# A graph kernel's edge tiles: 128 rows instead of 125, and one engine that begins all edge stores

## The chip, the cores and the metric

The kernel runs on one core of a Trainium2 chip. A core has five engines with an instruction queue each: TensorE (PE), VectorE (DVE), ScalarE (ACT), GpSimd (POOL) and SyncE (SP), and 16 DMA engines. Transfers are begun by SyncE and ScalarE (two hardware queues, q1 and q10 in the profile) and by GpSimd (a software queue, q0, for the gathers and scatters by index). The metric is device microseconds of one execution, median of three.

## What is computed

Four graph layers over 50000 nodes of 128 features and 12500 edges, each with a layer norm, a relu and a residual before and after. The layers are three GATv2 convolutions, a GCN, three hops of a weighted neighbour sum, and a gated sum of eight GCN-like heads.

```python
edge_index = jnp.stack([src, dst])
h = jnp.maximum(_layernorm(x), 0.0)
x = x + gat3(h, edge_index, edge_attr_32)      # three gatv2 layers
h = jnp.maximum(_layernorm(x), 0.0)
x = x + gcn(h, edge_index)
h = jnp.maximum(_layernorm(x), 0.0)
x = x + hops(h, src, dst, edge_weight)         # mean of x and three spmm
h = jnp.maximum(_layernorm(x), 0.0)
x = x + gated_heads(h, edge_index)

# one gatv2 layer
e = leaky_relu(xl[src] + xr[dst] + edge_attr @ We, 0.2)
ex = exp(e @ att - segment_max[dst])
out = segment_sum(ex / denom[dst] * xl[src], dst) + b
```

Edges come sorted by `dst`.

## The kernel before

Nodes without incoming edges need no neighbour sums, so a dense part goes over all nodes (`dense_first` and `dense_last`, 79 steps of up to 640 nodes as tiles of 128 rows), and the graph part works on edges alone. A table of records per edge (48 words in `records_d`, in order of dst) holds row numbers of what to gather, weights and the 32 edge attributes; `dense_first` makes it beside its own work. The kernel passes through stages, and a barrier of all engines ends each one (`phase`).

In the graph part an edge is a row. `P = 125` rows lie on the partitions of a tile, `T = 4` tiles are a chunk of `CH = 500` edges, and 25 chunks make the 12500 edges. `rows_of` views a chunk in DRAM as partition, tile, 128 words, so one edge transfer has 125 x 4 rows of 512 bytes. Buffers come in `SLOTS = 5` sets; chunk c uses set c mod 5.

A stage is written as a program for each engine. `chunk_steps(engine, K, lag, body)` runs steps n = 0, 1, ...; in step n, `stage(d)` gives chunk n - d, or nothing where there is none. So the order of the pieces in `body` is the order in the engine's queue. An engine passes on in order: a wait for a semaphore holds all behind it.

- `flags` (stages flags_d, flags_j, flags_3): builds rows of flags across all partitions. Per chunk a record load, a VectorE product with a diagonal, a TensorE matmul with ones, a ScalarE copy. SyncE waits for `s_diag >= i * SLOTS` before each load of round i, that is for the whole of the round before.
- `gat` (three layers): SyncE loads records (L686), GpSimd gathers rows (L724, eight gathers per chunk in layer 0 and four after it), TensorE transposes them and each tile's attributes (`ps_ea`, L767), ScalarE copies (`eat`, L831), matmuls, three scans on VectorE for segment maximum, denominator and sum, and SyncE's store of the row result `gat_out` (L698). Layer 0 also stores the gathered node rows into `x_src` and `x_dst` (L692, L693).
- `gcn_messages` (msg): SyncE loads the records and `x_src`, `x_dst`; VectorE adds the gathered layer result (L1111), makes layer-norm factors; ScalarE does twelve activations (L1080) into `h`, copies (L1089, L1090), and begins five stores: `self_src`, `self_dst` of the chunk two back (L1055, L1056), `gcn_sum` from the single buffer `urow` (L1060), and `x_src`, `x_dst` (L1071, L1072).
- `gcn_update` (upd): SyncE loads records, `x_src`, `x_dst`, `self_src`, `self_dst`; GpSimd gathers `gcn_sum`; VectorE adds (L1280, L1259), TensorE multiplies, ScalarE makes `h` in a single buffer and begins three stores (`x_src`, `x_dst`, `h_dst`).
- `hop` (three): record load, four gathers, product and scan, one row store begun by ScalarE out of a single buffer.
- `gate_messages`: eight gathers and eight scatters per chunk on GpSimd.
- `spread_back`: three VectorE operations over all edges, between the layers.

`hold` adds one to a semaphore that nothing waits for, after certain waits.

## Times and the profile before

| what | us |
|---|---|
| median of three | 6252.48 (6247.83 to 6256.85) |
| the profiled execution | 6248.64, of which the span is 6246.9 |

Stages of the profiled execution, by start and end in microseconds of its span:

| stage | from | to | length |
|---|---|---|---|
| ranks of edges | 25.7 | 394.7 | 369.0 |
| dense_first, with the records | 405.3 | 1591.1 | 1185.8 |
| flags_d | 1591.1 | 1665.4 | 74.3 |
| GATv2 layer 0 | 1669.9 | 2142.7 | 472.8 |
| spread back (one of four) | 2142.7 | 2182.9 | 40.2 |
| GATv2 layer 1 | 2182.9 | 2471.1 | 288.2 |
| GCN messages | 2840.1 | 3328.5 | 488.4 |
| GCN update | 3368.7 | 3850.0 | 481.3 |
| flags_j | 3850.0 | 3896.2 | 46.2 |
| first hop | 3896.2 | 4065.2 | 169.0 |
| gate messages | 4458.2 | 5093.1 | 634.9 |
| dense_last | 5093.1 | 6246.9 | 1153.8 |

Left out are GATv2 layer 2 (284.5), the other hops (170.1 and 172.1), flags_3 (50.8), the other spreads and the constants. "Busy" is the time in which an engine executed; in rows a busy share is over the stretch named. The DMA share is the mean over the core's 16 DMA engines. In a timeline row the first number is the start, the second the duration, and the bracket at the end says how long the engine was idle before, and what ended that. `x12` means that twelve like instructions are taken together. `SPq` and `ACTq` are the queues of these engines beginning a transfer.

### The profile page before, as it was taken

How to read it: one execution, taken by the hardware profiler on the slowest of the kernel's cores; microseconds unless marked ns; L12 is line 12 of the kernel's file. 1: busy time of each engine (PE TensorE's matmuls, PEld its weight loads, DVE VectorE, ACT ScalarE, POOL GpSimd, SP SyncE). 2: the span in 40 equal slices, each digit the busy share in tenths (PEclk: the TensorE clock that was granted, in tenths of full speed). 3: DMA queues.
4: the chain of work that ended last, by engine and by line, in shares of the span. 5: the costliest groups of instructions: out<-in, count | busy, mean ns of one | idle time of the engine just before them, and what ended most of it. 6: DMA issues, size and time to landing. Idle time of an engine off the chain costs nothing. (4 is left out here: it accounts for less than half of the span.)

```text
span 6246.9 us, 55836 instructions
## 1 busy us (share of the span) xinstructions
PE 3291.6 (53%) x11094; PEld 1838.3 (29%) x11094; DVE 3993.7 (64%) x13613; ACT 2273.2 (36%) x4534; POOL 2595.5 (42%) x2150
## 2 busy tenths in 40 slices
PE   4754444444366476771111322333232259999998
PEld 1224444444133243340111221222122223333332
DVE  6988888888466667774334223443454448888888
ACT  2335555555366344342331111000232324444443
POOL 3556666666265152532221221777488840000000
PEclk9975555555577688885555555555555569999999
DMA  2002222222233121223432443344333322222221
GB/s 91 1 26 76 69 76 69 74 71 66 56 78 80 43 55 43 51 49 93 116 112 72 114 114 72 81 78 76 72 80 78 79 72 71 71 71 71 71 71 48
DMA packets 640012, 446.77 MB, mean 72 GB/s; under 512 B 272244, under 2 KB 581599, under 8 KB 639315
## 3 DMA queue, kind: packets, MB, share of 16 engines
q1 hardware_dynamic: 366522, 250.97, 13.9%
q0 software_dynamic: 134272, 121.82, 9.0%
q10 hardware_dynamic: 138875, 70.41, 4.0%
q8 instruction: 93, 1.52, 0.1%
q14 instruction: 250, 2.05, 0.1%
HBM read 236.13 MB, written 210.61 MB: 72 GB/s over the span
## 5 line engine op out<-in xcount | busy, mean ns | idle before, releaser
L1895 PE MATMUL last_ps_z<-k_w,last_at 128*128 128x512 f32 (+1 forms) x1580 | 881.2, 640 | 0.0
L1950 DVE SCALAR_TENSOR_TENSOR last_res<-last_z,last_gate,last_res 128x128 f32<-128x128 f32 x2765 | 775.7, 347 | 47.3 <-issue 3.0
L1918 ACT ACTIVATE last_z<-last_ps_z 128x1024 f32<-128x1024 f32 (+1 forms) x395 | 404.9, 1025 | 663.4 <-PE last_ps_z L1896 663.4
L1870 POOL DMA_DIRECT2D out<-last_res x79 | 42.7, 541 | 1108.5 <-DVEq L1953 1108.5
L724 POOL DMA_INDIRECT gat_g<-gat_out,gat_rec x200 | 269.4, 1347 | 396.7 <-DMA gat_rec<-records_d 264.2
L724 POOL DMA_INDIRECT gat_g<-in_x,gat_rec x200 | 251.4, 1257 | 269.8 <-issue 171.3
L1802 PE MATMUL first_ps_t<-k_ident,first_row 128*128 128x128 f32 (+1 forms) x395 | 104.3, 429 | 485.5 <-ACTq L1759 485.5
L1190 POOL DMA_INDIRECT upd_g<-gcn_sum,upd_rec x100 | 120.9, 1209 | 447.9 <-DMA upd_rec<-records_d 410.2
L1896 PE MATMUL last_ps_z<-k_b3s,k_onesb 3*128 3x512 bf16 (+1 forms) x790 | 304.0, 385 | 0.0
L1443 POOL DMA_INDIRECT gate_g<-hops_sum,gate_rec x200 | 243.8, 1219 | 129.7 <-DMA gate_rec<-records_d 72.7
L1322 POOL DMA_INDIRECT hop_g<-hop,hop_rec x200 | 245.7, 1228 | 94.7 <-issue 58.8
L1431 POOL DMA_INDIRECT node_rows<-gate_row,gate_rec x200 | 259.6, 1298 | 61.0 <-issue 60.3
L391 POOL DMA_INDIRECT first_recinf<-node_info,first_recidx x200 | 254.0, 1270 | 68.1 <-issue 67.8
L1895 PEld LDWEIGHTS last_ps_z<-k_w,last_at 128*128 128x128 f32 (+1 forms) x1580 | 233.6, 187 | 161.4 <-issue 161.3
L1010 POOL DMA_INDIRECT msg_g<-gat_out,msg_rec x100 | 121.0, 1210 | 384.9 <-DVEq L1116 203.5
L400 POOL DMA_INDIRECT records_d<-first_rec,first_recpos x100 | 119.4, 1194 | 316.7 <-DVEq L489 281.6
L1896 PEld LDWEIGHTS last_ps_z<-k_b3s,k_onesb 3*128 3x128 bf16 (+1 forms) x790 | 71.7, 91 | 600.8 <-issue 600.8
L1465 PE MATMUL gate_ps_m<-k_ident,gate_msg 125*128 125x125 f32 x100 | 27.4, 429 | 390.8 <-DVEq L1559 390.8
L1824 PE MATMUL first_ps_y<-k_w,first_ht 128*128 128x128 f32 (+1 forms) x790 | 195.5, 434 | 64.9 <-ACT first_ht L1773 64.9
L1802 PEld LDWEIGHTS first_ps_t<-k_ident,first_row 128*128 128x128 f32 (+1 forms) x395 | 73.0, 219 | 508.5 <-ACTq L1759 508.5
L1280 DVE TENSOR_TENSOR upd_vv<-upd_vv,upd_g 125x512 f32<-125x512 f32 x25 | 17.3, 693 | 313.8 <-DMA upd_vv<-self_dst 290.8
L1206 PE MATMUL upd_ps_s<-k_ident,upd_vv 125*128 125x125 f32 x100 | 42.9, 429 | 330.6 <-DVEq L1283 330.6
(381 smaller groups left out, 9759.6 us busy)
## 6 DMA issues: line engine op xcount, KB each, us to landing
node_rows<-first_row SPq DMA_DIRECT2D x78, 660.0 KB
last_row<-node_rows SPq DMA_DIRECT2D x78, 660.0 KB
first_x<-in_x SPq DMA_DIRECT2D x78, 320.0 KB
out<-last_res POOLq DMA_DIRECT2D x78, 320.0 KB
gat_out<-gat_orow SPq DMA_DIRECT2D x75, 250.0 KB
hop<-hop_orow ACTq DMA_DIRECT2D x50, 250.0 KB
gat_rec<-records_d SPq DMA_DIRECT2D x75, 93.8 KB
rank_keyb_src<-in_src SPq DMA_DIRECT2D x1, 6250.0 KB, 18.2
```

The source lines that it names most:

```text
L391: nc.gpsimd.indirect_dma_start(R.inf[:, n, t, :], None, K.info[:, :], bass.IndirectOffsetOnAxis(ap=R.idx[:, n, t:t + 1], axis=0)).then_inc ...
L724: nc.gpsimd.indirect_dma_start(g[w][:, k * T + t, :], None, src[:, :], bass.IndirectOffsetOnAxis(ap=rec[w][:].bitcast(I32)[:, t, word:word ...
L1010: nc.gpsimd.indirect_dma_start(g[w][:, t, :], None, K.tab[2][:, :], bass.IndirectOffsetOnAxis(ap=rec[w][:].bitcast(I32)[:, t, R_RHO:R_RHO ...
L1322: nc.gpsimd.indirect_dma_start(g[u][:, t, :], None, source[:, :], bass.IndirectOffsetOnAxis(ap=rec[u][:].bitcast(I32)[:, t, word:word + 1] ...
L1431: nc.gpsimd.indirect_dma_start(K.rows[:, :], bass.IndirectOffsetOnAxis(ap=rec[w][:].bitcast(I32)[:, t, word:word + 1], axis=0), row[w][:, ...
L1443: nc.gpsimd.indirect_dma_start(g[w][:, k * T + t, :], None, K.taba[:, :], bass.IndirectOffsetOnAxis(ap=rec[w][:].bitcast(I32)[:, t, word:w ...
L1802: last = nc.tensor.transpose(ps_t3[:, t, 0:q], row[w][0:q, t, D:2 * D], K.ident[0:q, 0:q])
L1824: last = nc.tensor.matmul(ps_y[0:q, t, :], ht1[:, t, 0:q], K.w1[:], start=True, stop=True)
L1895: nc.tensor.matmul(ps_z[b][0:q, hs, :], at_[w][:, t, 0:q], K.w3[:, hs, :], start=True, stop=False)
L1896: last = nc.tensor.matmul(ps_z[b][0:q, hs, :], K.onesb[0:3, 0:q], K.b3s[:, hs, :], start=False, stop=True)
L1918: nc.scalar.activation(z[w][0:q, t], ps_z[b][0:q], ACT.Relu).then_inc(s.zread[b], 1)
L1950: nc.vector.scalar_tensor_tensor(out=res[w][0:q, t, :], in0=z[w][0:q, t, k, :], scalar=gate[w][0:q, t, k:k + 1], in1=before, op0=ALU.mult, ...
```

## The change

Edges are padded to `EP = 12800`, with `P = 128`, `CH = 512`, so that there are still 100 tiles and 25 chunks and as many instructions of each kind per chunk. The pad edges have node number N in the rank stage, and link to row EP, the row of zeros. The ranks' loads and the last record's attribute load come in two pieces, since the inputs have 12500 rows.

All edge stores go to SyncE: the stores of chunk n-4 stand in its list ahead of the loads of chunk n. `urow`, `h` of the update and `orow` of the hops get a buffer per slot. The matmuls' small result `ps_den` has a bank of its own. `hold` goes. The flags' loads wait for the chunk five back only.

`flags_d` also transposes each chunk's attributes (four transposes, one ScalarE copy, one store into `edge_attr_t`, 32 x 12800), and the three GATv2 layers load a 32x512 piece of it in place of four transposes and one ScalarE copy.

```diff
-P = 125
+P = 128
...
@@ flags: SyncE @@
+            def send(c):
+                sp.wait_ge(s.s_cp, c + 1)
+                sp.dma_start(ea[:, c * CH:(c + 1) * CH],
+                             eat[c % SLOTS][:].rearrange("p t e -> p (t e)")).then_inc(s.sent[c % SLOTS], 16)
+
             for i in peeled(sp, K.NI):
                 for u in range(SLOTS):
 
-                    sp.wait_ge(s.s_diag, i * SLOTS)
-                    hold(sp, s)
+                    if i:
+                        sp.wait_ge(s.s_diag, cnt(i - 1, u) + 1)
+                        sp.wait_ge(s.s_ps, cnt(i - 1, u) + 1)
                     sp.dma_start(rec[u][:], rows_of(table, i * (SLOTS * CH) + u * CH)).then_inc(s.rec[u], 16)
+                    if ea is not None and cnt(i, u) >= LAG:
+                        send(cnt(i, u) - LAG)
@@ flags: TensorE, then ScalarE @@
+                    if ea is not None:
+                        pe.wait_ge(s.rec[u], (i + 1) * 16)
+                        for t in range(T):
+                            last = nc.tensor.transpose(ps_ea[:, t, :], rec[u][:, t, R_EA:R_EA + 32], K.ident[:])
...
+                    if ea is not None:
+                        act.wait_ge(s.sent[u], 16 * i)
+                        nc.scalar.copy(eat[u][:], ps_ea[:])
@@ gat: SyncE, TensorE @@
                         sp.wait_ge(s.s_xp, c - SLOTS + 1)
-                        hold(sp, s)
+                        sp.wait_ge(s.s_e, c - SLOTS + 1)
+                        sp.wait_ge(s.gat[w], turn(c, w) * (16 * NG * T))
                     sp.dma_start(rec[w][:], rows_of(K.recd, at)).then_inc(s.rec[w], 16)
+                    sp.dma_start(eat[w][:], K.eat[:, at:at + CH]).then_inc(s.eal[w], 16)
...
-                        last = nc.tensor.transpose(ps_ea[:, t, :], rec[w][:, t, R_EA:R_EA + 32], K.ident[0:P, 0:P])
...
-                    nc.scalar.copy(eat[:], ps_ea[:])
@@ gcn_messages: SyncE @@
+                if c := stage(4):
+                    c, w, at = c
+                    sp.wait_ge(s.s_x1, c + 1)
+                    sp.dma_start(rows_of(K.xs, at), x[w][:, 0:T, :]).then_inc(s.stx[w], 16)
+                    sp.dma_start(rows_of(K.xd, at), x[w][:, T:2 * T, :]).then_inc(s.stx[w], 16)
+                    sp.wait_ge(s.s_h, c + 1)
+                    sp.dma_start(rows_of(K.vs, at), h[w][:, T:2 * T, :]).then_inc(s.sv[w], 16)
+                    sp.dma_start(rows_of(K.vd, at), h[w][:, 2 * T:3 * T, :]).then_inc(s.sv[w], 16)
+                    sp.wait_ge(s.s_row, c + 1)
+                    sp.dma_start(rows_of(K.tabu, at), urow[w][:]).then_inc(s.st[w], 16)
                 if c := stage(0):
                     c, w, at = c
@@ gcn_messages: ScalarE @@
-                if c2:
-                    c, w, at = c2
-                    act.wait_ge(s.s_h, c + 1)
-                    act.dma_start(rows_of(K.vs, at), h[w][:, T:2 * T, :]).then_inc(s.sv[w], 16)
-                    act.dma_start(rows_of(K.vd, at), h[w][:, 2 * T:3 * T, :]).then_inc(s.sv[w], 16)
-                if c3:
-                    c, w, at = c3
-                    act.wait_ge(s.s_row, c + 1)
-                    act.dma_start(rows_of(K.tabu, at), urow[:]).then_inc(s.s_st, 16)
...
-                    act.dma_start(rows_of(K.xs, at), x[w][:, 0:T, :]).then_inc(s.stx[w], 16)
-                    act.dma_start(rows_of(K.xd, at), x[w][:, T:2 * T, :]).then_inc(s.stx[w], 16)
...
-                    act.wait_ge(s.s_st, 16 * c)
-                    nc.scalar.copy(urow[:], ps_u[:])
+                    act.wait_ge(s.st[w], 16 * turn(c, w))
+                    nc.scalar.copy(urow[w][:], ps_u[:])
@@ gcn_update: SyncE (ScalarE loses the same stores) @@
+                if c := stage(4):
+                    c, w, at = c
+                    sp.wait_ge(s.s_x2, c + 1)
+                    sp.dma_start(rows_of(K.xs, at), x[w][:, 0:T, :]).then_inc(s.stx[w], 16)
+                    sp.dma_start(rows_of(K.xd, at), x[w][:, T:2 * T, :]).then_inc(s.stx[w], 16)
+                    sp.wait_ge(s.s_h, c + 1)
+                    sp.dma_start(rows_of(K.h2, at), h[w][:]).then_inc(s.sth[w], 16)
@@ hop: SyncE @@
+                if c := stage(4):
+                    c, w, at = c
+                    sp.wait_ge(s.s_row, c + 1)
+                    sp.dma_start(rows_of(out, at), orow[w][:]).then_inc(s.st[w], 16)
```

How instructions stand in two engines' queues shows what moves. ScalarE in the messages stage, one chunk's round, before (`msg_h` is the activations' result, `msg_urow` the row copy, `k_hd` the copy of the scan):

```order
L1071 DMA x_src<-msg_x 125x4x128
L1072 DMA x_dst<-msg_x 125x4x128
L1080 ACTIVATE msg_h<-msg_x,msg_sh,msg_sc 125x128 x12
L1089 COPY msg_urow<-msg_ps_u 125x512
L1090 COPY k_hd<-msg_us 128x500
L1055 DMA self_src<-msg_h 125x4x128
L1056 DMA self_dst<-msg_h 125x4x128
L1060 DMA gcn_sum<-msg_urow 125x4x128
L1066 COPY msg_hc<-k_hd 128x500
L1070 ACTIVATE msg_lnsd<-msg_lnvar 125x8
```

The same round after the change:

```order
L1099 ACTIVATE msg_h<-msg_x,msg_sh,msg_sc 128x128 x12
L1108 COPY msg_urow<-msg_ps_u 128x512
L1109 COPY k_hd<-msg_us 128x512
L1087 COPY msg_hc<-k_hd 128x512
L1091 ACTIVATE msg_lnsd<-msg_lnvar 128x8
```

The five stores have left ScalarE's queue; nothing else in it has moved. SyncE in the update stage, one step, before:

```order
L1171 DMA upd_rec<-records_d 125x4x48
L1172 DMA upd_x<-x_src 125x4x128
L1173 DMA upd_x<-x_dst 125x4x128
L1174 DMA upd_vv<-self_src 125x4x128
L1175 DMA upd_vv<-self_dst 125x4x128
```

And after:

```order
L1181 DMA x_src<-upd_x 128x4x128
L1182 DMA x_dst<-upd_x 128x4x128
L1184 DMA h_dst<-upd_h 128x4x128
L1191 DMA upd_rec<-records_d 128x4x48
L1192 DMA upd_x<-x_src 128x4x128
L1193 DMA upd_x<-x_dst 128x4x128
L1194 DMA upd_vv<-self_src 128x4x128
L1195 DMA upd_vv<-self_dst 128x4x128
```

The three stores belong to the chunk four back and stand ahead of the loads.

## Rows read from the trace of the kernel before

**Rows 1.** Table by stage: start:end, length, busy us of engines, PEclk, DMA share, GB/s.

```profile
1591.10:1665.40 74.30, 25.33 (x50) 3.31 (x50) 31.73 (x50) 26.34 (x50) 0.00 (x0) 0.50 0.16 33
1669.90:2142.70 472.80, 296.62 (x1050) 171.81 (x1050) 278.50 (x828) 279.91 (x520) 251.45 (x200) 0.72 0.29 74
...
2840.10:3328.50 488.40, 79.83 (x300) 62.10 (x300) 152.29 (x726) 164.79 (x401) 121.01 (x100) 0.50 0.40 110
3368.70:3850.00 481.30, 140.38 (x600) 124.50 (x600) 136.65 (x375) 60.69 (x150) 120.92 (x100) 0.54 0.41 112
3896.20:4065.20 169.00, 57.80 (x200) 40.65 (x200) 65.21 (x101) 14.65 (x25) 122.78 (x100) 0.50 0.35 78
4458.20:5093.10 634.90, 178.00 (x800) 163.80 (x800) 303.73 (x1176) 189.44 (x475) 503.36 (x400) 0.50 0.32 78
```

**Rows 2.** DMA queues in the GCN messages stage: packets, MB, share of 16 engines.

```profile
q10 hardware_dynamic: 63125, 32.00, 22.0%
q1 hardware_dynamic: 37875, 15.20, 11.2%
```

**Rows 3.** DMA, 3274 to 3281 us, stores alone: busy tenths, packets.

```profile
DMA  3333333333333333333333333333333333333333
...
DMA packets 1499, 0.76 MB, mean 109 GB/s; under 512 B 15, under 2 KB 1499, under 8 KB 1499
```

**Rows 4.** DMA, 5500 to 5514.6 us, one load of 128 rows: busy tenths, queue.

```profile
DMA  0991000059658983000000000000000000000009
...
q1 hardware_dynamic: 144, 0.68, 15.7%
```

**Rows 5.** DMA issues by line: duration ns min/median/max, first and last start.

```profile
L1072 ACTq DMA_DIRECT2D x_dst<-msg_x x25: 1230/4220/4920, 2861.2 to 3304.6; - x25
...
L1643 SPq DMA_DIRECT2D first_x<-in_x x79: 328/367/1702, 405.4 to 1534.1; - x79
```

**Rows 6.** ScalarE in the messages stage, in time: start us, us, what.

```profile
3022.14 4.72 ACT L1080 ACTIVATE msg_h<-msg_x,msg_sh,msg_sc 125x128 f32<-125x128 f32 x12 [6.41 <-issue]
```

**Rows 7.** First additions of the two GCN stages by line: first and last start.

```profile
L1111 DVE TENSOR_TENSOR msg_x<-msg_x,msg_g x25: 691/692/694, 2856.3 to 3289.7; 125x512 f32<-125x512 f32 x25
...
L1280 DVE TENSOR_TENSOR upd_vv<-upd_vv,upd_g x25: 691/693/694, 3383.4 to 3827.5; 125x512 f32<-125x512 f32 x25
```

**Rows 8.** GATv2 layer 0, all engines, in time: start us, us, what.

```profile
1926.25 1.64 DVE L611 BATCH_NORM_STATS2 gat_lnst<-gat_g 125x6 f32<-125x128 f32 x8 [7.78 <-DMA gat_g<-in_x,gat_rec]
...
1936.52 0.59 ACT L848 COPY gat_orow<-gat_ps_o 125x512 f32<-125x512 f32 x1 [0.15 <-issue]
...
1937.55 0.72 SPq L686 DMA_DIRECT2D gat_rec<-records_d  x1
...
1939.77 1.64 DVE L611 BATCH_NORM_STATS2 gat_lnst<-gat_g 125x6 f32<-125x128 f32 x8
...
1944.32 1.54 POOL L724 DMA_INDIRECT gat_g<-in_x,gat_rec  x1 [8.58 <-PE gat_ps_ea L767]
...
1955.49 1.21 POOL L724 DMA_INDIRECT gat_g<-in_x,gat_rec  x1 [0.30 <-issue]
...
1960.74 0.49 DVE L611 BATCH_NORM_STATS2 gat_lnst<-gat_g 125x6 f32<-125x128 f32 x2 [7.42 <-DMA gat_g<-in_x,gat_rec]
```

**Rows 9.** VectorE at the end of the update stage, in time.

```profile
3829.45 1.22 DVE L1259 TENSOR_TENSOR upd_x<-upd_x,upd_ps_y 125x1024 f32<-125x1024 f32 x1
...
3836.72 1.22 DVE L1259 TENSOR_TENSOR upd_x<-upd_x,upd_ps_y 125x1024 f32<-125x1024 f32 x1 [3.20 <-PE upd_ps_y L1215]
```

**Rows 10.** GATv2 layer 1, early and late stretch, columns of rows 1.

```profile
2207.00:2240.00 33.00, 27.43 (x79) 13.16 (x78) 19.71 (x32) 9.95 (x18) 17.96 (x15) 0.73 0.16 35
2250.00:2431.00 181.00, 155.24 (x721) 89.87 (x719) 153.73 (x267) 99.84 (x171) 99.97 (x72) 0.99 0.30 63
```

**Rows 11.** The page's group of TensorE transposes in the gate stage.

```profile
L1465 PE MATMUL gate_ps_m<-k_ident,gate_msg 125*128 125x125 f32 x100 | 27.4, 429 | 390.8 <-DVEq L1559 390.8
```

**Rows 12.** VectorE groups in the stage flags_3: busy us, mean ns, idle before.

```profile
L568 DVE TENSOR_TENSOR flags_diag<-k_identb,flags_rec 125x500 bf16<-125x500 bf16 x25 | 17.0, 679 | 38.8 <-DMA flags_rec<-records_d 22.9 <-PE flags_ps_ps L579 15.8
```

More of the change, by code:

```diff
@@ L44, in phase @@
 def phase(nc, at, names, slots=(), each=SLOTS):
-    one = {name: nc.alloc_semaphore(f"{at}_{name}") for name in ("s_held", *names)}
+    one = {name: nc.alloc_semaphore(f"{at}_{name}") for name in names}
     many = {name: [nc.alloc_semaphore(f"{at}_{name}{u}") for u in range(each)] for name in slots}
@@ L645, in gat @@
     NG = 2 if first_layer else 1
-    with phase(nc, f"gat{l}", names, ["rec", "gat", "keep"]) as (block, s):
+    with phase(nc, f"gat{l}", names, ["rec", "eal", "gat", "keep"]) as (block, s):
         rec = [s.sb(f"rec{u}", [P, T, REC]) for u in range(SLOTS)]
@@ L653, in gat @@
         hst = [s.sb(f"hst{u}", [D, T, P]) for u in range(SLOTS)]
-        eat = s.sb("eat", [32, T, P])
+        eat = [s.sb(f"eat{u}", [32, CH]) for u in range(SLOTS)]
         er, el = s.sb("er", [D, CH]), s.sb("el", [D, CH])
@@ L1300, in hop @@
         ac = s.sb("ac", [D, CH])
-        orow = s.sb("orow", [P, T, D])
+        orow = [s.sb(f"orow{u}", [P, T, D]) for u in range(SLOTS)]
         ps_m, ps_o = s.ps("m", [D, T, P]), s.ps("o", [P, T, D])
@@ L1305, in _, with body @@
         def _(sp):
-            def loads(i, u):
-                if again(i):
-                    sp.wait_ge(s.s_m, cnt(i - 1, u) + 1)
-                    hold(sp, s)
-                sp.dma_start(rec[u][:], rows_of(K.recj, i * (SLOTS * CH) + u * CH)).then_inc(s.rec[u], 16)
-            ahead(sp, K, loads)
+            def body(n, u, stage):
+                if c := stage(4):
+                    c, w, at = c
+                    sp.wait_ge(s.s_row, c + 1)
+                    sp.dma_start(rows_of(out, at), orow[w][:]).then_inc(s.st[w], 16)
+                if c := stage(0):
+                    c, w, at = c
+                    if again_chunk(n):
+                        sp.wait_ge(s.s_m, c - SLOTS + 1)
+                    sp.dma_start(rec[w][:], rows_of(K.recj, at)).then_inc(s.rec[w], 16)
+            chunk_steps(sp, K, 4, body)
+            for u in range(SLOTS):
+                sp.wait_ge(s.st[u], 16 * K.NI)
         @block.gpsimd
```

196 lines of the change are left out of this document (90 added, 106 removed).

## The prediction

> **What bounds the kernel now.** I read the profile as a table by stage, then, stage by stage, which wait ends last. The table [rows 1] gives each stage its length, the busy time of each engine, TensorE's granted clock and the DMA share. In most stages one engine nearly fills its steps: in the gate stage GpSimd has 400 gathers and scatters of 503.36/400 = 1.26 us, and with the 0.30 us of issue that stands between two of them [rows 8] that is 16 x 1.56 = 24.9 of the 25.1 us of a chunk (634.9 less its ends, over 25). Two stages are different: the GCN messages (488.4 us) and the GCN update (481.3 us) have every engine under 35% busy and a DMA share of just .40 and .41 at 110 and 112 GB/s. They look idle and are not.
>
> The packet counts tell why. In the messages stage SyncE's and ScalarE's queues have 37875 + 63125 packets [rows 2], that is 25 chunks x 8 transfers x 505: 500 rows of data and 5 packets more for each transfer. In the last stage one load of 128 rows has 144 packets, 128 + 16 [rows 4]. I read the extra packets as one completion per DMA engine: a transfer of 125 rows uses 5 engines of 16, one of 128 rows all 16. Two rows agree. While ScalarE's queue alone is busy, 1499 packets pass in 7 us, 214 per us, and all that time the share stands at three tenths [rows 3]; while the 128-row load runs, it stands at nine tenths [rows 4]. And the queues' shares sum to 22.0 + 11.2 = 33.2%, 5.3 of 16 engines [rows 2]. So five engines are full and eleven idle. The chunk's 8 x 505 = 4040 packets over the period of 18.06 us (one addition of chunk's rows to the next, (3289.7 - 2856.3)/24 [rows 7]) are 224 per us, close to the 214 of one queue alone. The update's period is (3827.5 - 3383.4)/24 = 18.5 us [rows 7], with eight transfers as well.
>
> The issuing engines feel it: ScalarE's begin of a store takes 4.22 us in the median, where SyncE's of a 128-row load takes 0.367 [rows 5].
>
> **The change part by part.** All is summed against the profiled execution, 6248.64 us with a span of 6246.9, which is 3.8 below the median of 6252.48.
>
> Messages. With 128 rows a transfer spreads over 16 engines. The DMA work itself, share times length over 25 chunks, is .40 x 488.4/25 = 7.8 us when spread evenly, 8.0 with 2.4% more rows. The engines' own busy times per chunk are 164.79/25 = 6.6 (ScalarE) and 152.29/25 = 6.1 (VectorE) [rows 1]; they are partly in series, since the twelve activations (4.72 us [rows 6]) wait for VectorE's scale and the scan waits for ScalarE's copies, so the period from these lies between 6.6 and 12.7; the five store issues between two rounds of activations go from ScalarE and with them the largest piece of the gap. A third loop is new: SyncE now begins chunk n-4's stores, the last of which waits for the row copy, before it loads chunk n. From record load to the addition I count C = 2 (load) + 4 gathers x 1.51 (a gather of 1.21 and the 0.30 gap) + 4 (landing, below) = about 12 us. The row copy lies two periods and some 6 us of activations and copies behind the addition (4.72 [rows 6] and two copies of 0.6 as the one in [rows 8]), so 4P >= 2P + 6 + C, or P >= 9. I take **9.3**. The ends of the stage, 488.4 - 24 x 18.06 = 55.0, are filled with the same transfers; I scale them to 37. New length 24 x 9.3 + 37 = 260: **-228**. Bounds for P: 8.0 and 12.7, that is -259 and -146.
>
> Update. The transfers would allow .41 x 481.3/25 = 7.9, 8.1 with more rows. The step behind it is a recurrence on VectorE and TensorE: while transfers no longer hold it, at the end of the stage, one addition follows another after 3836.72 - 3829.45 = 7.27 us, the second ending a wait for TensorE [rows 9]; 7.4 with more rows. I take P = **8.1**, and 34 for the ends (481.3 - 24 x 18.5 = 37): 228, **-253**. The stores that leave ScalarE's queue for SyncE's cost 8 issues x 0.37 = 3.0 us of SyncE per chunk, less than P. The bounds: 7.4 (-270) and 12 (-159), if SyncE's order (a store of chunk n-4 waited for ahead of every load of n) binds as above.
>
> A 256 KB transfer is priced by the Trainium skill, page "DMA: Bandwidth & Descriptors", section "Anatomy of one DMA", at 2.0 us + bytes/436e3. By it the update's 2.2 MB per chunk (112 GB/s over 481.3 us and 25 chunks) would need 4.9 us of transfer and P would be the recurrence's 7.4, 17 us less than I sum. The trace speaks for slower transfers of 512-byte rows: 1499 packets in 7 us on five engines [rows 3] are some 110 GB/s, 350 on sixteen.
>
> GATv2 layer 0. Here the period is that of a loop over two chunks: from one late normalization to the next, 1960.74 - 1926.25 = 34.5 us [rows 8]. It is made of 10.3 to the row copy (1936.52), 1.0 to the record load's issue (1937.55), 6.8 to the first gather (1944.32: the row names a TensorE transpose as releaser, but the one asked for is five chunks old; what came last is the record load, behind the row store on the same five engines), 12.4 for eight gathers to 1956.70, and 4.0 for the landing. With sixteen engines I take the third down to half, 3.4, and the landing to 2.7; the ScalarE copy of 0.6 that goes is worth half of itself. That leaves 10.0 + 1.0 + 3.4 + 12.4 + 2.7 = 29.5, 14.75 us per chunk, where a chunk whose gathers are in time took 13.5 (1926.25 to 1939.77). 34.5/2 - 14.75 = 2.5, on 21 chunks 52, and a little at the ends: **-55**. If the shorter record load hides behind something else, -20; if the 13.5 is nearly reached, -80.
>
> GATv2 layers 1 and 2. VectorE fills the step of 9.53 us (181/19 [rows 10]); the four transposes and one ScalarE copy taken away lie beside it. 2.4% more columns on each VectorE operation are +0.2 a chunk, less a shorter tail: **+3** each. The row load of transposed attributes costs SyncE 0.4 us per chunk, hidden.
>
> Flags. flags_d takes 74.3 us, with TensorE busy 25.33 of them at a clock of .50, in a ring without double buffers: VectorE writes a diagonal, TensorE multiplies it, and each waits for the other [rows 1]. Four transposes, a ScalarE copy of 0.6 us and a store are added in each chunk. Transposes at that clock took 27.4/100 = 0.27 us each [rows 11], four 1.1 us; the copy adds 0.5 beside them. In series they make 1.6, and I take +1.3 x 25 = **+32** (0 if hidden, 60 with the added wait for the record load). The two other flag stages lose a stall at each fifth chunk: 22.9 us of DMA waits in flags_3 [rows 12], of which 10 stay for the first load: **-10**, and -6 for its sister with smaller records.
>
> The rest. Four spread-backs, some 40 us each in the table of stages, are VectorE's alone over 12500, now 12800 columns: 160 x .024 = **+4**; the ranks, half of it hidden, **+4**. Hops are 122.78 us of gathers in 169.0; of the rest the store's landing on five engines is a part: -2.5 x 3 = **-7.5**. The gate stage stays GpSimd's: **-3** for its ends. A gather of 128 rows may cost GpSimd 2.4% more: 1.21 x .024 x 900 gathers = at most +26; I take none, as a gather's 1.21 hardly varies, and keep +26 for the range. The dense stages are untouched.
>
> Sum: -228 - 253 - 55 + 6 + 32 - 16 + 8 - 7.5 - 3 = **-516.5**, so 6248.64 - 516.5 = **5732**.
>
> **The rivals.** (A) As above.
>
> (B) The width is right, but SyncE's single queue in order takes its place: a load of n waits behind a store that waits for VectorE's or ScalarE's result of n-4. Then P is about 12 in both stages: 24 x (2.7 + 3.9) = +158, **5890**. For it: SyncE's list holds eight transfers per chunk, three or four with waits ahead of them. Against it: the results are four chunks old when asked for.
>
> (C) TensorE's clock. In 33 us early in GATv2 layer 1 the granted clock was .73, a mean of its levels of 1.2 and 2.4 GHz, with 27.43/79 = 0.35 us of TensorE per instruction; later it was .99 with 155.24/721 = 0.22 [rows 10]. Four transposes fewer per chunk, 34 instead of 38, may leave the engine longer at the lower level: 34 x 0.35 = 11.8 us against a step of 9.6, +2.2, on half of 50 chunks +55: **5787**. Against it: nearly all of TensorE's work stays, and the early stretch had gaps that the later one has not.
>
> (D) Slower than before. The 214 to 224 packets per us might not be five engines' rate but that of one shared place, the memory's port or the generation of descriptors. Then a chunk has 4096/224 = 18.3 us of transfers in both stages however many engines are used: messages +6 and update -5 (24 x 0.24 and 24 x -0.2), no gain in layer 0, and what is added stays: +32 - 16 + 8 + 6 - 3 = +27; with +10 for gathers, +38: **6287**. It decides if the packet rate stays below 226 per us. Against it: the share stands at five engines' worth, and one queue reaches nearly what two do.
>
> That the change doesn't do what it says: a transfer of 128 rows that still took five engines would look like (D), and [rows 4] shows one that took sixteen.
>
> **How the numbers follow.** A .67, B .16, C .12, D .05. The forecast is A's 5732. The low end takes A with the low bounds of the update, layer 0 and the messages, 17 + 25 + 31, which already are not likely all at once: 5659, rounded to 5655. The high end takes in C and most of the way to B, with +26 for gathers: 5870. About 0.2% is what a measurement of this kernel can tell from no change; A, B and C lie all beyond it, so faster .95, within .01, slower .04.
>
> **What would show it.** In the changed kernel: 16 packets over the data for each transfer, 8 x 528 = 4224 packets a chunk; DMA share above .8 in both GCN stages; issues of 0.3 to 0.5 us; periods of the additions of 9.3 and 8.1; flags_d near 106 us; layer 0 near 418; layers 1 and 2 near 290. (B) would show as SyncE's loads issued long after their buffers were free and a DMA share of .6; (C) as a clock near .5 to .7 in layer 1's whole length; (D) as a share of .4 with sixteen trailing packets. I would be wrong above all if small-row transfers on sixteen engines didn't reach three times the rate of five.

## The result and the profile after

| | median us | span of the profiled run |
|---|---|---|
| before | 6254.66 (6247.83 to 6260.81) | 6246.9 |
| after | 5582.35 (5579.56 to 5589.26) | 5577.6 |

The ratio is 0.8927, with a 95% interval of 0.8916 to 0.8938. The forecast was 5732 with a range from 5655: the way was right, but between the two profiled executions the gain was 669 us and not 517, and the time lies below the range.

By stage, from the start of one to the start of the next in the two profiled executions:

| stage | before | after | change | forecast |
|---|---|---|---|---|
| ranks | 369.0 | 375.3 | +6 | +4 |
| dense_first, with the records | 1185.9 | 1136.6 | -49 | 0 |
| flags_d | 78.7 | 100.4 | +22 | +32 |
| GATv2 layer 0 | 472.9 | 388.3 | -85 | -55 |
| layers 1 and 2 | 572.9 | 577.4 | +5 | +6 |
| GCN messages | 488.5 | 281.2 | -207 | -228 |
| GCN update | 481.3 | 270.4 | -211 | -253 |
| flags_j and flags_3 | 97.0 | 82.3 | -15 | -16 |
| three hops | 511.2 | 465.3 | -46 | -7.5 |
| gate messages | 634.9 | 541.1 | -94 | -3 |
| spreads | 164.5 | 168.0 | +3 | +4 |
| dense_last | 1153.8 | 1154.7 | +1 | 0 |

Two groups of stages missed, in opposite ways. Four stages with many gathers on GpSimd gained some 210 us more than forecast (dense_first 49, layer 0 30, hops 38, gate 91). The two GCN stages gained 63 us less.

The table of windows of the kernel after, columns as in rows 1: dense_first, flags_d, layer 0, layer 1, messages, update, hop 1, gate.

```profile
411.90:1548.00 1136.10, 550.35 (x2370) 490.99 (x2370) 927.02 (x4394) 638.67 (x1606) 625.64 (x558) 0.50 0.24 74
1548.40:1644.20 95.80, 45.48 (x147) 18.06 (x150) 32.33 (x50) 38.30 (x75) 0.00 (x0) 0.50 0.21 43
1648.50:2036.80 388.30, 255.32 (x950) 149.18 (x950) 280.61 (x828) 271.50 (x495) 208.28 (x200) 0.80 0.37 96
...
2078.00:2368.00 290.00, 229.23 (x850) 127.00 (x850) 206.82 (x353) 120.96 (x200) 108.05 (x100) 0.83 0.37 60
2741.50:3022.60 281.10, 81.52 (x300) 53.64 (x300) 150.29 (x726) 166.57 (x401) 94.89 (x100) 0.50 0.92 196
3063.60:3333.90 270.30, 128.14 (x600) 117.57 (x600) 136.07 (x375) 60.93 (x150) 100.55 (x100) 0.63 0.93 204
...
3375.40:3529.00 153.60, 57.71 (x208) 37.24 (x208) 67.12 (x107) 14.64 (x25) 105.15 (x111) 0.50 0.42 91
...
3881.80:4422.00 540.20, 179.15 (x800) 161.22 (x800) 303.86 (x1176) 189.94 (x475) 405.69 (x400) 0.52 0.36 92
```

Against [rows 1], two columns speak. In the gate stage's row GpSimd has the same 400 operations in 405.69 us where it had 503.36. In the messages and update rows the DMA share is .92 and .93 where it was .40 and .41: the DMA engines are full again, at 196 and 204 GB/s.

The DMA queues in the messages stage after, the answer to [rows 2]:

```profile
q1 hardware_dynamic: 105600, 48.35, 60.5%
q0 software_dynamic: 3200, 6.56, 30.9%
```

105600 packets are 25 x 8 x (512 + 16), as forecast: sixteen packets behind the data of each transfer. The hardware queue's share is 0.605 x 281.1/25 = 6.8 us of a chunk. The second line is the surprise: the gathers take 0.309 x 281.1/25 = 3.5 us of a chunk, for 6.56 MB. In the messages stage of the kernel before, the same queue stood at

```profile
q0 software_dynamic: 8000, 6.52, 6.6%
```

which is 0.066 x 488.4/25 = 1.3 us of a chunk.

GpSimd's gathers and the additions whose starts give the period, by line, in the kernel after:

```profile
L1456 POOL DMA_INDIRECT gate_g<-hops_sum,gate_rec x200: 938/944/1915, 3884.2 to 4368.8; - x100
...
L1126 DVE TENSOR_TENSOR msg_x<-msg_x,msg_g x25: 691/693/694, 2757.9 to 3002.0; 128x512 f32<-128x512 f32 x25
...
L1293 DVE TENSOR_TENSOR upd_vv<-upd_vv,upd_g x25: 691/693/721, 3078.9 to 3314.7; 128x512 f32<-128x512 f32 x25
```

A gather takes GpSimd 944 ns where the 1.21 us of [rows 8] stood. The periods are (3002.0 - 2757.9)/24 = 10.17 us and (3314.7 - 3078.9)/24 = 9.82, against 18.06 and 18.5 from [rows 7] and forecasts of 9.3 and 8.1.

So two questions: what made the gathers shorter on GpSimd, and what makes their transfers long in the GCN stages? Of the runs below, rows126, rows127, msg_direct and gate_pad are single executions; the others are medians of four or eight.

### The profile page after: what moved, and what is told of

The parts are those of the page before. It is cut to its first block and busy times, and to the rows that moved or that the text cites. A ratio compares the mean times of both kernels' runs of the same rounds, so it can differ in the third digit from the quotient of the medians.

```text
span 5577.6 us, 54547 instructions
## 1 busy us (share of the span) xinstructions
PE 3261.7 (58%) x10889; PEld 1795.3 (32%) x10894; DVE 3961.9 (71%) x13617; ACT 2262.3 (41%) x4484; POOL 2175.2 (39%) x2150
## 3 DMA queue, kind: packets, MB, share of 16 engines
q8 instruction: 91, 1.49, 0.1%
## 5 line engine op out<-in xcount | busy, mean ns | idle before, releaser
L749 POOL DMA_INDIRECT gat_g<-gat_out,gat_rec x200 | 214.2, 1071 | 446.6 <-DMA gat_rec<-records_d 397.9
L749 POOL DMA_INDIRECT gat_g<-in_x,gat_rec x200 | 208.3, 1041 | 257.0 <-DMA gat_rec<-records_d 201.7
L1341 POOL DMA_INDIRECT hop_g<-hop,hop_rec x200 | 198.3, 991 | 127.0 <-DMA hop_rec<-records_j 73.1
L1456 POOL DMA_INDIRECT gate_g<-hops_sum,gate_rec x200 | 193.5, 967 | 116.8 <-issue 60.3
L1445 POOL DMA_INDIRECT node_rows<-gate_row,gate_rec x200 | 212.2, 1061 | 61.0 <-issue 60.7
L395 POOL DMA_INDIRECT first_recinf<-node_info,first_recidx x200 | 191.0, 955 | 80.4 <-issue 54.2
L1355 ACT COPY hop_orow<-hop_ps_o 128x512 f32<-128x512 f32 x75 | 43.9, 585 | 418.9 <-PE hop_ps_o L1370 418.9
L1818 PE MATMUL first_ps_t<-k_ident,first_h 128*128 128x128 f32 (+1 forms) x395 | 104.5, 430 | 179.2 <-ACTq L1768 179.2
L314 POOL TENSOR_SCALAR rank_ohpt_src<-rank_pbi_src,k_part 98x128 f32<-98x128 int32 x100 | 124.9, 1249 | 206.1 <-DVE rank_pbi_src L265 204.4
L1833 PEld LDWEIGHTS first_ps_y<-k_w,first_ht 128*128 128x128 f32 (+1 forms) x790 | 175.8, 329 | 68.2 <-ACT first_ht L1782 67.6
```

What stands on the lines that cost most here:

```text
L314: nc.gpsimd.tensor_scalar(ohpt[k, b][:], pbi[k, b][:], K.part[0:K.NP, :], None, ALU.is_equal).then_inc(s.by_name[f"down_{k}"], 1)
L395: nc.gpsimd.indirect_dma_start(R.inf[:, n, t, :], None, K.info[:, :], bass.IndirectOffsetOnAxis(ap=R.idx[:, n, t:t + 1], axis=0)).then_inc ...
L749: nc.gpsimd.indirect_dma_start(g[w][:, k * T + t, :], None, src[:, :], bass.IndirectOffsetOnAxis(ap=rec[w][:].bitcast(I32)[:, t, word:word ...
L1341: nc.gpsimd.indirect_dma_start(g[u][:, t, :], None, source[:, :], bass.IndirectOffsetOnAxis(ap=rec[u][:].bitcast(I32)[:, t, word:word + 1] ...
L1445: nc.gpsimd.indirect_dma_start(K.rows[:, :], bass.IndirectOffsetOnAxis(ap=rec[w][:].bitcast(I32)[:, t, word:word + 1], axis=0), row[w][:, ...
L1456: nc.gpsimd.indirect_dma_start(g[w][:, k * T + t, :], None, K.taba[:, :], bass.IndirectOffsetOnAxis(ap=rec[w][:].bitcast(I32)[:, t, word:w ...
```

## Experiments: the width, the place of the stores

**rows125.** The changed program with the old width: are the stores' place, the buffers, the moved transposes worth anything?

```diff
-P = 128
+P = 125
```

(The pieces that only padding needs go with it.)

> The changed program with tiles of 125 rows again (25 chunks of 500 edges, no padding); SyncE begins the stores, buffers per slot, attributes transposed once. Theory 1, the width is all: transfers go back to five engines, the messages and update stages take 485 to 500 us each with periods near 18.1 and 18.5 us, GpSimd's gathers go back from 0.94 to 1.21 us, gate stage near 635 us; total 6230 to 6280. Rival, the place of the stores carries a good part: messages and update stay under 450 us each and the total is under 6150.

Measured: 6260.61 us, ratio to the kernel before 1.0018 [1.0007, 1.0029]. Messages take 486 us and the update 499, with periods of 17.87 and 19.02; the gate stage 631. The whole gain is the width's; the rest of the change costs some 10 us by itself: flags_d +21 and the update +21, less the flags' stalls and a few us in most other stages, 31 us in sum.

```profile
2851.00:3337.00 486.00, 86.97 (x300) 63.60 (x300) 149.46 (x726) 166.84 (x401) 120.97 (x100) 0.50 0.40 111
3378.00:3877.00 499.00, 141.32 (x600) 125.20 (x600) 135.06 (x375) 60.67 (x150) 122.72 (x100) 0.55 0.42 108
```

These windows of messages and update in rows125 have the share and the GB/s of [rows 1], with all eight transfers now in one queue instead of two: five engines are the limit, not a queue.

**stores_act.** The other way round: 128 rows, with ScalarE beginning the stores of messages, update and hops again.

```diff
-                    sp.dma_start(rows_of(K.xs, at), x[w][:, 0:T, :]).then_inc(s.stx[w], 16)
-                    sp.dma_start(rows_of(K.xd, at), x[w][:, T:2 * T, :]).then_inc(s.stx[w], 16)
...
+                    act.dma_start(rows_of(K.xs, at), x[w][:, 0:T, :]).then_inc(s.stx[w], 16)
+                    act.dma_start(rows_of(K.xd, at), x[w][:, T:2 * T, :]).then_inc(s.stx[w], 16)
...
```

> The changed program with the stores of messages, update and hops begun by ScalarE at their old places, rows of 128 and buffers per slot kept. Theory 1, the DMA engines are the bound (share .92): no difference, 5560 to 5610, periods 10.2 and 9.8 as in the changed kernel. Rival, SyncE's place is what frees the stage: ScalarE again spends 0.5 to 2.5 us in each issue, the messages period rises above 12 us, total above 5640. A second rival, two queues are better than one: under 5560.

Measured: 5582.92 us, the same as the kernel after. Within it the messages stage is 15 us longer (295 for 280, period 10.78) and the update 16 shorter (254 for 269, 9.23). By line, as in [rows 5], ScalarE's begin of the same store:

```profile
L1092 ACTq DMA_DIRECT2D x_dst<-msg_x x25: 616/1490/2559, 2762.2 to 3024.6; - x25
```

It takes 1.49 us in the median, where 4.22 stood, so ScalarE is held still. The place of the stores moves 15 us between two stages and brings nothing in sum: in messages SyncE's place is the better one by 0.6 us of a chunk, in the update ScalarE's.

## Experiments: what sets a gather's time on GpSimd

The numbers of packets in the software queue give the forms. A gather of 125 rows has 8000/100 = 80 packets (the line above), one of 128 rows 3200/100 = 32: five and two for each of 16 engines. Of the 80, by their sizes in the trace, 15 are of eight rows (4096 bytes) and 5 of one row, and 60 are small: I read this as five engines with 25 rows each, and the others with as many packets but no rows. Of the 32, 16 are of eight rows and 16 are small: each engine has its eight rows in one packet, and a completion.

**rows126** tries a third width. 126 = 14 x 9.

> The changed program with tiles of 126 rows (12600 edges padded, 25 chunks). 126 is 14 x 9, so 14 engines with 9 rows each. What sets a gather's time on GpSimd, 1.209 us with 125 rows (25 rows and 5 packets for each engine) and 0.944 us with 128 (8 rows, 2 packets)? Theory P, packets written per engine: 3 per engine, 1.03 us. Theory N, rows per engine: 9, 0.96 us. Rival: it is the plain number 128, then 1.2 us. DMA: row transfers of 504 rows on 14 engines, 8 x 504 x 27 ns / 14 = 7.8 us of a chunk and the gathers' share, a period near 11 in the messages stage; total 5650 to 5750.

Measured: 5592.19 us, and by line and by queue (messages stage):

```profile
L1041 POOL DMA_INDIRECT msg_g<-gat_out,msg_rec x100: 992/996/1442, 2752.2 to 2998.6; - x100
...
q1 hardware_dynamic: 103600, 47.59, 61.4%
q0 software_dynamic: 4800, 6.46, 25.5%
```

103600 = 25 x 8 x (504 + 14): fourteen engines. 4800/100 = 48 packets are three per engine. The gather takes 996 ns, between the two theories' 1.03 and 0.96; the plain number 128 falls. A form with both, rows r and packets p for an engine, goes through the three widths: 794 + 7.8 r + 44.2 p ns. Three numbers fitted to three points prove nothing yet. (The total was expected 60 to 160 us too high: 14 engines instead of 16 hardly show, the messages stage takes 276 us and the update 264.)

**rows127** puts this to a hard test, far from the three points that made it.

> The changed program with tiles of 127 rows (12700 edges padded, 25 chunks). 127 is prime, so a transfer has one engine. A row transfer of 508 packets of 27 ns is then 13.7 us, eight of them 110 us of a chunk: messages and update 2700 to 2900 us each, hops near 450 each, gate near 900 to 1100, layer 0 near 1400; total 11500 to 13500. GpSimd's gathers: 125, 126 and 128 rows took 1209, 996 and 944 ns with 25, 9, 8 rows and 5, 3, 2 packets for each engine; a line through the three in rows r and packets p is 794 + 7.8 r + 44.2 p, so 127 rows and 17 packets make 2.54 us. Rivals: the number of rows alone, then near 1.0 us and a total below 6500 if transfers too spread over sixteen engines; packets alone, from 125 and 128: 0.77 + 0.088 x 17 = 2.27 us.

Measured: 14350.51 us for the same work with one row less per tile, and for the gathers

```profile
L1041 POOL DMA_INDIRECT msg_g<-gat_out,msg_rec x100: 2545/2550/2552, 4967.6 to 7089.3; - x100
```

2550 ns, where the form gave 2540; packets alone would have given 2.27 us. Messages took 2393 us and the update 2479, both below the 2700 to 2900 expected. The total is over the range that I gave all the same, since dense_first (1802), the hops (1545) and the gate stage (1537), where rows and gathers are on the path, grew more than I had worked out. The rule behind the widths is in the Trainium skill, page "DMA: Bandwidth & Descriptors", section "Why a DMA increments its semaphore by 16 and not by 1": a transfer takes the largest number of engines up to 16 that divides the size of the slowest dimension on both of its sides, for GpSimd's queue too. The packets agree with it at all four widths (5, 14, 1 and 16 engines).

The widths side by side, stage lengths in us from first to last instruction (125 is the run rows125):

| rows | gather, ns | dense_first | layer 0 | hops | gate |
|---|---|---|---|---|---|
| 125 | 1209 | 1179 | 467 | 508 | 631 |
| 126 | 996 | 1151 | 393 | 465 | 548 |
| 128 | 944 | 1135 | 385 | 464 | 531 |
| 127 | 2550 | 1802 | 1277 | 1545 | 1537 |

From 126 to 128 the gate stage falls by 17 us for 400 x 52 ns = 21; from 125 to 128 by 100 for 400 x 265 = 106. Width changes the transfers as well, so one run holds the width and changes GpSimd alone.

**gate_pad.**

```diff
                             ).then_inc(s.gat[w], 16)
+                            nc.gpsimd.memset(idle[:], 0.0)
+                            nc.gpsimd.drain()
```

(and the same behind each scatter)

> The changed kernel with a small memset on a tile of its own and a drain behind each of the gate stage's 16 gathers and scatters of a chunk: d us more of GpSimd per operation, some 0.2 to 0.4 by the shape, to be read from the trace. Theory, GpSimd's own time per gather is the whole of the gate stage: it grows from 531 us by 0.9 to 1.0 x 400 x d, so with d = 0.27 it would be back at the 631 us of 125 rows. Rival, the 100 us of that stage came from transfers on sixteen engines (row loads, landings): the stage grows by less than half of 400 x d.

Measured: the gate stage takes 1436 us instead of 531, the others keep their times. The added piece was far longer than I had thought, by GpSimd's timeline in this kernel:

```profile
4001.28 0.17 POOL L1451 MEMSET gate_idle<- 128x64 f32 x1
4003.47 0.98 POOL L1446 DMA_INDIRECT node_rows<-gate_row,gate_rec  x1 [2.02 <-issue]
4004.45 0.17 POOL L1451 MEMSET gate_idle<- 128x64 f32 x1
4007.04 0.98 POOL L1446 DMA_INDIRECT node_rows<-gate_row,gate_rec  x1 [2.41 <-issue]
```

The memset is 0.17 us, and the drain holds GpSimd for two more. An operation's step is 4007.04 - 4003.47 = 3.57 us, where it was 0.98 + 0.30 = 1.28: +2.29, times 400 is 916, and the stage grew by 905. So the stage follows GpSimd's own time one to one, and the 100 us are GpSimd's 0.25 us per operation, which I had priced at nothing. The added step is nine times the one in question: gate_pad shows which engine the stage follows, the widths show by how much.

In dense_first the way is longer. Its 400 gathers and scatters by index give GpSimd 105 us, and the stage 49. VectorE's busy time falls too, from 973.31 to 927.02 us with the same 4394 instructions. In the timeline of the kernel before, a VectorE operation on 128x5 begins with a row of GpSimd's additions and ends with the last of them (580.01 + 1.52):

```profile
575.52 1.55 POOL L1668 TENSOR_TENSOR first_xb<-first_x,first_b 128x640 f32<-128x640 f32 x1
575.54 6.03 DVE L623 SCALAR_TENSOR_TENSOR first_ln12shift<-first_ln12mv,first_ln12rstd 128x5 f32<-128x5 f32 x1
580.01 1.52 POOL L1676 TENSOR_TENSOR first_xa<-first_x,k_b2row 128x640 f32<-128x640 f32 x1
```

After the change the longest such holds are those of another operation of this kind:

```profile
L650 DVE SCALAR_TENSOR_TENSOR first_ln02shift<-first_ln02mv,first_ln02rstd x26: 166/3622/3636, 434.0 to 1507.5; 128x5 f32<-128x5 f32 x26
```

GpSimd, done sooner with its gathers, has two additions waiting there and not four. That this is where dense_first's 49 us come from is argued from these rows; no run holds it apart.

## Experiments: what makes the gathers' transfers slow

**msg_direct** leaves the index out in one stage.

```diff
-                        nc.gpsimd.indirect_dma_start(
-                            g[w][:, t, :], None, K.tab[2][:, :],
-                            bass.IndirectOffsetOnAxis(ap=rec[w][:].bitcast(I32)[:, t, R_RHO:R_RHO + 1], axis=0)
-                        ).then_inc(s.gat[w], 16)
+                        gp.dma_start(g[w][:, t, :], K.tab[2][bass.ds(at + t * P, P), :]).then_inc(s.gat[w], 16)
```

> The changed kernel, in the messages stage without the gather by index: GpSimd loads the chunk's own 4 x 128 rows of the same table in order instead, so what is added there is another row. Packets of a gather (8 rows, 4096 bytes) took 159 ns at best and 860 ns in the mean in this stage. Theory G, rows at random places in memory are slow beside the other traffic: the packets fall to 150 to 250 ns, the software queue's share from 31% to under 12%, the period from 10.2 to 8 to 8.6 us. Theory Q, any transfer of the software queue suffers beside a full hardware queue: packets stay over 600 ns and the period within 0.7 us of 10.2.

Measured: 5538.35 us; the messages stage takes 235 us with a period of 8.50. Its queues:

```profile
q1 hardware_dynamic: 105600, 48.35, 73.1%
q0 software_dynamic: 3200, 6.56, 8.2%
```

The same 3200 packets and 6.56 MB as after, in 8.2% of 236 us instead of 30.9% of 281.1: 19 us of all engines, not 87. So it is not the queue. It is the rows that are read, or the index itself; and is it that the rows lie at random? Two hops of the kernel after speak against both. Hop 1 gathers by `J_POSD`, each row once; hop 2 by `J_LINK`, which sends each edge without a link to the same row of zeros. Queues of hop 1, then of hop 2, in windows of 153.6 and 155 us (hop 1's window has the first 11 gathers of hop 2 in it):

```profile
q0 software_dynamic: 3474, 7.15, 22.2%
q1 hardware_dynamic: 28512, 6.79, 19.8%
```

```profile
q0 software_dynamic: 3017, 6.17, 68.7%
q1 hardware_dynamic: 26400, 6.76, 18.8%
```

The same kind of gather by index, and three times the share. The inputs are drawn at random: with 12500 edges into 50000 nodes, e^-0.25 = 78% of nodes have no edge that comes in, and so many of the rows gathered by a link are one and the same. Messages, update and layers 1 and 2 gather by such a link, too.

The trace of before shows it too, more weakly. Hop 1 and hop 2 there:

```profile
q0 software_dynamic: 8000, 6.52, 15.9%
```

```profile
q0 software_dynamic: 8000, 6.52, 25.9%
```

**zeros** gives each partition its own row of zeros.

```diff
-    TS(ri[:, :, R_RHO], R.x[2][:], float(K.EP), None, ALU.add)
-    TS(ri[:, :, R_SIGD], R.x[3][:], float(K.EP), None, ALU.add)
-    TS(ji[:, :, J_LINK], R.x[3][:], float(K.EP), None, ALU.add)
+    TS(ri[:, :, R_RHO], R.x[2][:], K.far[0:P, :], None, ALU.add)
+    TS(ri[:, :, R_SIGD], R.x[3][:], K.far[0:P, :], None, ALU.add)
+    TS(ji[:, :, J_LINK], R.x[3][:], K.far[0:P, :], None, ALU.add)
```

(`K.far` is EP + partition; the tables get 128 rows of zeros, and the subtraction ahead uses the same column.)

> The changed kernel with 128 rows of zeros at the end of each gathered table instead of one: an edge without a link reads row 12800 + its partition, where all such edges (78% by the data) read row 12800 before. Same counts and sizes of everything else. Theory H, many engines reading one row at once is what makes a gather's packets slow: in the messages stage they fall from 860 ns to under 300, in hops 2 and 3 from 1100 and 1050 ns to about the 255 of hop 1 (which has no such row), the messages stage falls to 235 to 245 us, the update to 225 to 250, the total to 5480 to 5520. Rival, reading by index at random is slow in itself beside a full hardware queue: packets stay over 600 ns and the total within 15 us of 5582.

Measured: 5455.94 us, ratio to before 0.8732 [0.8718, 0.8747], 126 us less than the kernel after. Queues in messages, then in hop 2 (windows of 240 and 143 us), then the table of windows for messages and update:

```profile
q1 hardware_dynamic: 105600, 48.35, 71.8%
q0 software_dynamic: 3200, 6.56, 9.9%
```

```profile
q1 hardware_dynamic: 25406, 6.75, 20.8%
q0 software_dynamic: 3104, 6.36, 18.1%
```

```profile
2772.00:3012.00 240.00, 79.10 (x300) 53.75 (x300) 153.29 (x728) 165.30 (x401) 97.15 (x100) 0.50 0.82 229
3050.00:3260.00 210.00, 113.28 (x600) 103.70 (x600) 137.66 (x376) 60.99 (x150) 106.12 (x100) 0.69 0.97 262
```

The gathers' share falls from 30.9% to 9.9% in messages and from 68.7% to 18.1% in hop 2. Messages take 236 us for 280 (period 8.51), the update 206 for 269 (7.32), the hops 429 together for 464. These 142 us are the row's price; the constants stage takes back 13 and dense_first 11 (1148 for the 1137 of msg_direct, with 11 us more of VectorE's busy time, and the same in zeros16). The gain was larger than I expected (5480 to 5520), by the update and the hops. The many engines' reads of one row are shown as the cause; how the memory holds them up is not.

The DMA share has to be read with care near 1: it adds up the times of packets, which can overlap within an engine. In the update of zeros it is 1.08 between 3080 and 3230 us, while the period is 7.32.

**zeros_before.** The same edit in the kernel before.

> The kernel before, tiles of 125 rows, with 128 rows of zeros. Theory, on five engines the row transfers set the period and the gathers' packets (282 ns in messages, 402 ns in hop 2) matter little: total 6235 to 6255. Rival, the one row cost as much before: the total falls by over 40 us.

Measured: 6261.96 us, ratio 1.0024 [1.0013, 1.0034]. That is 7 us over what was expected: its constants stage is 13 us longer, for the added rows of zeros, and messages (483) and update (479) don't move. With five engines full of row transfers the one row cost nothing that counts. It became a cost with the change.

**runs.** If the DMA engines are the bound, fewer packets help as well.

```diff
+def runs_of(dram, start, n=CH):
+    return dram[bass.ds(start, n), :].rearrange("(p t) d -> p t d", p=P)
...
-                    sp.dma_start(rows_of(K.xs, at), x[w][:, 0:T, :]).then_inc(s.stx[w], 16)
+                    sp.dma_start(runs_of(K.xs, at), x[w][:, 0:T, :]).then_inc(s.stx[w], 16)
```

(and so for all loads and stores of the four tables)

> The changed kernel with the four tables that only pass a chunk's rows on (x_src, x_dst, self_src, self_dst) in the order of partitions, so that a partition's four tiles are one run of 2048 bytes instead of four of 512. A 2048-byte packet took 84 ns in the layer that loads the transposed attributes, four of 512 take 108. Six of eight transfers of a chunk in messages and update: 6 x (512 x 27 - 128 x 84)/16 = 1.15 us less DMA work per chunk. Theory 1, DMA engines are the bound: periods 10.2 and 9.8 fall by 1.0 to 1.3, total 5515 to 5540. Rival, the wait for the gathers' slow packets sets the period: less than 15 us of gain.

Measured: 5555.93 us, ratio 0.8894 [0.8879, 0.8910]: 26 us of gain where 42 to 67 were expected. The update's period fell by 0.97 us (to 8.85), as expected, the one of messages by 0.38 only (to 9.79), and the share there fell too:

```profile
2743.00:3018.00 275.00, 81.39 (x300) 53.59 (x299) 154.90 (x726) 166.16 (x400) 96.04 (x100) 0.50 0.83 200
```

I take it that in messages it is in part the wait for a gather's slow landing, in the chain from record load to addition, and not the sum of transfers. In the kernel after, VectorE's addition waits 71.4 us for gathers between 2760 and 3000 us; in msg_direct it waits once, 9.4 us at the start. In the update the gain is the one worked out from the sum.

**zeros_runs.** Both.

> Both edits together. If both theories hold, DMA work is 6.8 - 1.15 + 1.0 = 6.7 us per chunk and the periods are those of the engines: about 8 in messages (the direct load gave 8.5 at a DMA share of .82) and 7.4 to 7.8 in the update, whose recurrence is 7.3; total 5440 to 5480. If the DMA engines were no bound beside the hot row, the same as with the zero rows alone.

Measured: 5458.44 us, ratio 0.8738 [0.8723, 0.8753], no better than the zero rows alone. Periods are 8.51 and 7.18. Messages keep the 8.5 that msg_direct and zeros gave as well, though the DMA share over the stage is .72 now and was .82: so transfers don't set it, and it is a period of the engines' own. Which of their waits closes that loop no run shows. The update, at a share of .84, is near the recurrence of [rows 9], 7.27.

**zeros16.** The version to keep, with fewer rows to set up.

> As with the 128 rows of zeros, but 16 of them, chosen by the partition modulo 16. Setting up 128 rows in seven tables made the constants stage 36 us, before 23; 16 rows should make it 24 to 26. If 16 different rows are enough to spread the reads, packets stay under 300 ns in messages and hops and the total is 5440 to 5450; if not, hops 2 and 3 take back over 10 us and it is over 5460.

Measured: 5448.07 us, ratio 0.8713 [0.8698, 0.8729]. The constants stage is 26 us, and messages, update and hops keep their 236, 204 and 430 us. Sixteen rows are enough: the period of the update is 7.27, that of messages 8.51. This version beats both kernels: 134 us below the changed one.

## Why the prediction was right or wrong

**Right.** The reading of what bound the two GCN stages: five engines of sixteen, from the packets behind the data. rows125 and rows126 carry it (5 and 14), and the mean packet of the hardware queues takes as long on sixteen engines as on five: 0.332 x 488.4 x 16 us/101000 = 25.7 ns before, 0.605 x 281.1 x 16/105600 = 25.8 after. This also ends rival (D): 4224 packets in 10.17 us are 415 per us. (Its price was short: the rate of 224 counts the completions, so its chunk has 4224/224 = 18.9 us and not 18.3.) Right, too, that the stores' place is worth nothing in sum (stores_act). Rival (B)'s period of 12 did not come about; of its mechanism the update shows 0.6 us of a chunk, and messages the opposite. Right that the flags lose a stall (-15 for -16), and that layers 1 and 2 stay VectorE's (+5 for +6). Rival (C) did not come about in sum: in layer 1's whole length the granted clock is .83 after, where it was .87, and the stage is as long as forecast.

**The step that failed first: the gathers on GpSimd.** The prediction put "I take none, as a gather's 1.21 hardly varies, and keep +26 for the range". It bounded the term on one side only. A price that doesn't vary among the gathers of one trace had been measured at one width only, and the very argument of the prediction, that width changes how a transfer is cut, holds for what GpSimd has to write down for a gather. It was -0.265 us for each gather, as the four widths show; in the gate stage (405.69 for 503.36 us of GpSimd, 541 for 635 us of stage) it carries through at full price, and gate_pad shows that stage following GpSimd. The term "gate -3" should have been -94, "first 0" -49, the hops' -7.5 should have been -46 (some 80 of shorter gathers, by 300 x 0.265, of which the row of zeros takes 35 back). Dense_first gives 49 us for 105 us less of GpSimd's busy time (625.64, and 730.30 in the window of that stage before), by the rows above in part through VectorE.

**Layer 0** was forecast at -55 and gave -85. Two terms of its two-chunk loop were mis-sized. In the kernel after, in time:

```profile
1912.34 0.44 SPq L713 DMA_DIRECT2D gat_rec<-records_d  x1
...
1914.97 0.94 POOL L749 DMA_INDIRECT gat_g<-in_x,gat_rec  x1 [4.36 <-DMA gat_rec<-records_d]
...
1923.85 1.94 POOL L749 DMA_INDIRECT gat_g<-in_x,gat_rec  x1 [0.30 <-issue]
```

From the record load's issue to the first gather it is 2.6 us, not the 3.4 that I took nor the 6.8 of [rows 8], and the eight gathers take 10.8 us (1914.97 to 1925.79), not 12.4. With both, the loop of the forecast comes to 27.1 us, 13.6 a chunk, as long as the 13.5 of a chunk whose gathers are in time. VectorE hardly waits for them any more; its normalization in this stage, before and after, with its idle time last:

```profile
L611 DVE BATCH_NORM_STATS2 gat_lnst<-gat_g 125x6 f32<-125x128 f32 x200 | 41.1, 279 | 98.4 <-DMA gat_g<-in_x,gat_rec 98.4
```

```profile
L638 DVE BATCH_NORM_STATS2 gat_lnst<-gat_g 128x6 f32<-128x128 f32 x200 | 41.0, 277 | 21.6 <-DMA gat_g<-in_x,gat_rec 21.4
```

**The GCN stages: the step "share times length".** I took the DMA work of a chunk as .40 x 488.4/25 = 7.8 us and spread it evenly. For the hardware queue that holds (6.8 us after). For the gathers it does not: their 1.3 us of a chunk became 3.5, since on sixteen engines, all of them loaded, reads of the one row of zeros hold each other up. So 6.8 + 3.5 = 10.3 us of transfers per chunk stand behind a period of 10.17, and the update's 9.82. The forecast took the update's recurrence as the floor, 7.4; with the row taken away the period is 7.32, below the 8.1 that the sum of transfers was to allow, as packets can overlap within an engine. For messages the period without the row is 8.5, not the 9.3 that my loop over SyncE gave.

So both GCN terms were too high in the engines' own time and too low by the row, and the two errors hid each other. Without the row, messages take 236 us and the update 206, 24 and 22 below the lengths forecast; the row puts 44 and 63 on top. That their sum missed by 63 us only is luck.

The price in the prediction from the Trainium skill, page "DMA: Bandwidth & Descriptors", section "Anatomy of one DMA", is a fit for transfers begun by GpSimd, and the update's row transfers are begun by SyncE and ScalarE. By it the update's period was to be the recurrence's 7.4 and its transfers 4.9 us of a chunk. The period measured 9.82 with the one row of zeros and 7.32 without it; the hardware queue alone took 0.653 x 270.3/25 = 7.1 us of a chunk, so the price is too low for these 512-byte rows.

**flags_d** came at +22 instead of +32: TensorE is busy 45.48 us for 25.33, that is 0.8 us more per chunk, and not all of the copy adds to it. rows125 shows that cost without any gain; whether 128 rows could do without that part wasn't tried.

In numbers, the forecast's 5732 against 5580: gathers on GpSimd -209 (dense_first 49, layer 0 30 with its shorter load, hops 38, gate 91), the row of zeros and the loops +63, flags_d -10, the rest +3. Without the row, which cost another 35 us in the hops, the time would by these numbers have lain some 295 us below the forecast and not 152 (an estimate). The range failed since it was built from one side: the unknown price of the gathers was added to its high end, and none was taken off its low end.

## What to carry to other kernels

The number of rows in a tile decides on how many DMA engines a transfer runs: 128 rows ran on sixteen, 126 on fourteen and only some 10 us slower, 125 on five, 127 on one. Padding by 2.4% was well spent. Look in the trace at the packets behind the data to see how many engines there are. It also sets what an indexed gather costs the engine that issues it, so every operation whose form changes needs a price with both signs. And don't let missing indices share one row: sixteen rows of zeros for one were worth 134 us here, and nothing in the kernel before, where something else was the bound.

## What the hardware showed that was not expected

- GpSimd's time for a gather of one row per partition follows 794 + 7.8 x rows + 44.2 x packets (ns, for one engine): 1209, 996, 944 and 2550 ns at 125, 126, 128 and 127 rows.
- Reads of one 512-byte row by many engines slow each other: with sixteen engines the gathers took 68.7% of the engines' time in hop 2 and 22.2% in hop 1, and with 128 rows of zeros 18.1% in hop 2; with five engines the first two were 25.9% and 15.9%.
- A drain on GpSimd behind a gather or scatter holds it for about 2 us.
- One row less per tile, 127 for 128, took the program from 5582 to 14351 us.
- A VectorE operation on 128x5 that begins beside GpSimd's additions on 128x640 can last as long as they do: 6.03 us beside four of them, where the shortest of its kind takes 0.17.
- The DMA share in the profile can pass 1, as in the 1.08 of the update in zeros.
